# Front FFN of one tile in three chunks, mix sums in any free bank, new instruction orders, and 45 zero matmuls

### What is the reference?

```python
x = x + 0.5 * ffn(layernorm(x))          # silu(x Wg^T) * (x Wu^T), hidden 384, int weights / 127
x = x + attention(layernorm(x))          # 16 query heads, 4 key heads, head size 8, causal softmax,
                                         # layernorm of the output with ln_g, ln_b, then @ Wo + bo
x = x + 0.5 * ffn(layernorm(x))          # the same FFN weights
```

### Which lines change?

The front FFN of tile 3 is done in three chunks (`gate_up.front.3.c`, with its own `silu`, `hmul` and `down` for each) instead of whole. The sums of `mix` have a bank in the order list and take their turn in it as every other step does, so there is no bank set aside for them, and `scores` and `logits` may use banks 6 and 7 as a pair. All four orders are new. The zero matmuls are 45, all in the front: 37 ahead of the first transpose, one between the first two and seven behind the second, where there were 30, none and ten (and one later on).

```diff
@@ PE_ORDER @@
-    warm.25/7 warm.26/7 warm.27/7 warm.28/7 warm.29/7 turn.ln1.1/6 turn.ln1.0/0 warm.30/7 warm.31/7 warm.32/7 warm.33/7
-    warm.34/7 warm.35/7 warm.36/7 warm.37/7 warm.38/7 warm.39/7 turn.ln1.2/6 gate.front.0/0 gate.front.1/1 up.front.0/2
-    up.front.1/3 up.front.2/6 turn.ln1.3/0 gate.front.2/4 down.front.0.0/1 down.front.1.0/5 gate.front.3/4 up.front.3/1
-    down.front.2.0/6 bias.0/0 turn.ln2.0/1 down.front.3.0/4 k.0/6 turn.ln2.1/1 q.0/5 v.0/4 q.1/1 turn.ln2.2/3 k.1/2 q_spread.0/5
...
+    warm.25/7 warm.26/7 warm.27/7 warm.28/7 warm.29/7 warm.30/7 warm.31/7 warm.32/7 warm.33/7 warm.34/7 warm.35/7 warm.36/7
+    turn.ln1.0/6 warm.37/7 turn.ln1.1/0 warm.38/7 warm.39/7 warm.40/7 warm.41/7 warm.42/7 warm.43/7 warm.44/7 gate.front.0/6
+    turn.ln1.2/1 gate.front.1/2 up.front.0/0 up.front.1/3 gate.front.2/6 up.front.2/2 down.front.0.0/1 down.front.1.0/3
+    turn.ln1.3/2 down.front.2.0/1 bias.0/3 gate_up.front.3.1/2 turn.ln2.0/1 gate_up.front.3.0/0 gate_up.front.3.2/3 turn.ln2.1/6
+    q.0/7 k.0/1 q.1/4 k.1/0 turn.ln2.2/6 q_spread.0/5 down.front.3.0/1 down.front.3.1/1 down.front.3.2/1 scores.1.0/23
...
+    logits.4.1/67 scores.13.0/01 logits.4.0/23 mix.2.2/4 mix.2.1/4 mix.3.3/4 scores.13.1/67 mq.5/5 logits.4.2/01 scores.12.1/23
+    mix.3.2/4 mix.4.1/5 logits.5.2/67 logits.5.0/01 scores.12.0/23 mix.3.1/4 mix.3.0/4 mix.2.0/4 mix.4.4/5 scores.14.1/67
...
@@ SCALAR_ORDER @@
-    high.ln1.1 high.ln1.0 gate_weights.0 up_weights.0 high.ln1.2 silu.front.0 down_weights.0 silu.front.1 high.ln1.3
...
+    high.ln1.0 gate_weights.0 high.ln1.1 up_weights.0 high.ln1.2 silu.front.0 silu.front.1 down_weights.0 silu.front.2
+    q_weights.0 high.ln1.3 bo_all.0 turned.ln2.0 silu.front.3.0 turned.ln2.1 q_high.0 silu.front.3.2 k_high.0 q_high.1
+    silu.front.3.1 turned.ln2.2 k_high.1 spread_copy.0 exp_table.0 spread_copy.1 k_high.2 m_rows.0 q_high.2 v_copy.1 m_rows.1
...
@@ VECTOR_ORDER @@
-    stats.ln1.0 aggr.ln1.0 stats.ln1.1 aggr.ln1.1 norm.ln1.0 mean.0 norm.ln1.1 stats.ln1.2 aggr.ln1.2 stats.ln1.3 low.ln1.1
-    low.ln1.0 norm.ln1.2 aggr.ln1.3 low.ln1.2 norm.ln1.3 heads.0 hmul.front.0.0 bias_high.0 hmul.front.1.0 bias_low.0 low.ln1.3
...
+    mean.0 stats.ln1.0 aggr.ln1.0 stats.ln1.1 aggr.ln1.1 norm.ln1.0 stats.ln1.2 norm.ln1.1 aggr.ln1.2 low.ln1.0 stats.ln1.3
+    norm.ln1.2 aggr.ln1.3 low.ln1.1 low.ln1.2 norm.ln1.3 hmul.front.0.0 bq_scaled.0 hmul.front.1.0 hmul.front.2.0
+    residual.front.0 bias_high.0 stats.ln2.0 residual.front.1 aggr.ln2.0 stats.ln2.1 low.ln1.3 aggr.ln2.1 residual.front.2
+    norm.ln2.0 stats.ln2.2 heads.0 norm.ln2.1 aggr.ln2.2 bias_low.0 wo_g.0 hmul.front.3.0 norm.ln2.2 q_low.0 k_low.0
+    hmul.front.3.1 hmul.front.3.2 residual.front.3 rmax.1.0 rmax.0.0 stats.ln2.3 rmax.3.0 aggr.ln2.3 wo_centred.0 rmax.2.0
...
@@ POOL_ORDER @@
-    spread.1 power.ln1.0 power.ln1.1 power.ln1.2 masks.2 masks.0 power.ln1.3 masks.4 pair.0 masks.1 spread.0 v_weights.0
...
+    masks.0 spread.1 power.ln1.0 power.ln1.1 power.ln1.2 masks.2 spread.0 masks.3 power.ln1.3 masks.1 pair.0 v_weights.0
...
-MIX_BANK = 7
...
         return (FREED_BY[kind],) + rest[:2]
     if kind in ("q", "k"):
         return (f"{kind}_high",) + rest if rest[0] in ON_POOL else rest_of(kind, rest[0])
+    if kind == "mix":
+        return ("o_copy", rest[0] // 2)
     return (FREED_BY[kind],) + rest
 
 
 
+FIRST_MIX, LAST_MIX = {}, {}
+for _s in PE:
+    if _s[0] == "mix":
+        FIRST_MIX.setdefault(_s[1] // 2, _s)
+        LAST_MIX[_s[1] // 2] = _s
 SLOT, BEFORE, _last = {}, {}, {}
 for _word, _s in zip(PE_ORDER.split(), PE):
     if "/" in _word:
         _banks = [int(c) for c in _word.split("/")[1]]
         SLOT[_s] = _banks[0]
+        if _s[0] == "mix" and FIRST_MIX[_s[1] // 2] != _s:
+            continue
         BEFORE[_s] = []
         for _b in _banks:
             if _b in _last and _last[_b] not in BEFORE[_s]:
                 BEFORE[_s].append(_last[_b])
             _last[_b] = _s
-MIX_ORDER, FIRST_MIX, LAST_MIX = [], {}, {}
-for _s in PE:
-    if _s[0] == "mix":
-        if _s[1] // 2 not in FIRST_MIX:
-            MIX_ORDER.append(_s[1] // 2)
-            FIRST_MIX[_s[1] // 2] = _s
-        LAST_MIX[_s[1] // 2] = _s
 
 
 def score_parts(t):
@@ -256,7 +258,8 @@
 
             return m_stat[:, blocks, :].rearrange("p t (a c) -> p t a c", a=PAIRS)[:, :, :, M_ROW:M_ROW + IN_PAIR]
 
-        mix_sums = psum[:, MIX_BANK, 0:PAIRS * P]
+        def mix_sums(i):
+            return bank(*FIRST_MIX[i])[:, 0:PAIRS * P]
 
         done = {kind: ctx.enter_context(nc.semaphore(f"{kind}_done")) for kind in KINDS}
         landed = {n: ctx.enter_context(nc.semaphore(f"{n}_landed")) for n in
@@ -473,13 +476,14 @@
                 i = w // 2
                 pe.wait_ge(*after("exp", w, u // 2))
                 pe.wait_ge(*after("v_copy", u // 2))
-                if FIRST_MIX[i] == ("mix", w, u) and i != MIX_ORDER[0]:
-                    pe.wait_ge(*after("o_copy", MIX_ORDER[MIX_ORDER.index(i) - 1]))
+                if FIRST_MIX[i] == ("mix", w, u):
+                    begin("mix", w, u)
+                sums = mix_sums(i)
                 for a in range(PAIRS):
                     rows = probs[w][:, u // 2, a, u % 2, :].rearrange("p (t y z) -> p y t z", t=2, y=2)
                     for y in range(2):
                         r = KB * (2 * a + y)
-                        last = part(mix_sums[r:r + KB, P * (w % 2):P * (w % 2) + P], v_diag[:, u, a, :], rows[:, y, :, :],
+                        last = part(sums[r:r + KB, P * (w % 2):P * (w % 2) + P], v_diag[:, u, a, :], rows[:, y, :, :],
                                     start=(FIRST_MIX[i] == ("mix", w, u)))
                 return last
 
@@ -578,7 +582,7 @@
 
             def o_copy(i):
                 act.wait_ge(*after(*LAST_MIX[i]))
-                return copy(mixed[:, i, :, :].rearrange("p x (t q) -> p x t q", q=KB), mix_sums.rearrange("p (t x q) -> p x t q", x=2, q=KB))
+                return copy(mixed[:, i, :, :].rearrange("p x (t q) -> p x t q", q=KB), mix_sums(i).rearrange("p (t x q) -> p x t q", x=2, q=KB))
 
             run = dict(gate_weights=gate_weights, up_weights=up_weights, down_weights=down_weights, q_weights=q_weights, bo_all=bo_all_, high=high_,
                        turned=turned_, silu=silu, tanh=tanh, q_high=q_high, spread_copy=spread_copy, k_high=k_high, v_copy=v_copy, m_rows=m_rows,
```

More of the change, by code:

```diff
@@ new lines @@
+    turn.ln1.0/6 warm.37/7 turn.ln1.1/0 warm.38/7 warm.39/7 warm.40/7 warm.41/7 warm.42/7 warm.43/7 warm.44/7 gate.front.0/6
+    turn.ln1.2/1 gate.front.1/2 up.front.0/0 up.front.1/3 gate.front.2/6 up.front.2/2 down.front.0.0/1 down.front.1.0/3
+    turn.ln1.3/2 down.front.2.0/1 bias.0/3 gate_up.front.3.1/2 turn.ln2.0/1 gate_up.front.3.0/0 gate_up.front.3.2/3 turn.ln2.1/6
+    q.0/7 k.0/1 q.1/4 k.1/0 turn.ln2.2/6 q_spread.0/5 down.front.3.0/1 down.front.3.1/1 down.front.3.2/1 scores.1.0/23
+    scores.0.0/67 scores.3.0/45 q_spread.1/0 k.2/1 mq.0/6 wo_mean.0/7 scores.2.0/23 scores.6.0/45 scores.7.0/01 q.2/7 v.1/6
@@ new lines @@
+    mq.1/2 v.2/7 turn.ln2.3/6 q_spread.2/3 scores.4.0/01 logits.1.0/67 scores.5.0/45 v.0/2 mq.3/3 q.3/0 scores.8.1/67
+    scores.10.1/45 logits.0.0/23 scores.8.0/01 logits.3.1/67 scores.9.0/45 v.3/2 mq.2/3 q_spread.3/0 scores.9.1/67 logits.2.1/23
+    logits.2.0/45 scores.11.1/01 scores.10.0/67 k.3/2 mq.4/3 logits.3.0/01 scores.11.0/45 mix.0.0/2 mix.1.1/2 mix.1.0/2
+    logits.4.1/67 scores.13.0/01 logits.4.0/23 mix.2.2/4 mix.2.1/4 mix.3.3/4 scores.13.1/67 mq.5/5 logits.4.2/01 scores.12.1/23
+    mix.3.2/4 mix.4.1/5 logits.5.2/67 logits.5.0/01 scores.12.0/23 mix.3.1/4 mix.3.0/4 mix.2.0/4 mix.4.4/5 scores.14.1/67
@@ new lines @@
+    mix.4.2/5 mix.4.3/5 logits.5.1/01 scores.15.1/23 oturn.1/4 oturn.0/6 mq.6/7 mix.4.0/5 mix.5.4/5 mix.5.3/5 logits.6.2/01
+    scores.15.0/23 logits.6.1/67 mix.5.2/5 mix.5.5/5 mix.5.1/5 mix.5.0/5 scores.14.0/01 turn.inner.0/4 logits.6.0/23
+    turn.inner.1/6 oturn.2/7 proj.0/4 proj.1/5 mq.7/6 logits.6.3/01 turn.inner.2/7 logits.7.1/23 mix.6.5/6 mix.6.2/6 mix.6.1/6
+    logits.7.3/01 logits.7.0/45 logits.7.2/23 proj.2/7 mix.6.4/6 mix.6.0/6 mix.7.2/6 mix.6.6/6 mix.7.3/6 mix.6.3/6 mix.7.5/6
+    mix.7.7/6 mix.7.4/6 mix.7.6/6 mix.7.0/6 mix.7.1/6 turn.ln3.0/7 turn.ln3.2/4 turn.ln3.1/5 oturn.3/2 gate.back.0/6 up.back.0/7
@@ L67 @@
+    turn.inner.3/4 gate.back.2/2 proj.3/3 up.back.2/4 up.back.1/6 gate.back.1/5 down.back.0.0/3 turn.ln3.3/2 down.back.2.0/7
+    gate_up.back.3.0/2 gate_up.back.3.2/5 gate_up.back.3.1/4 down.back.1.0/3 down.back.3.0/7 down.back.3.2/7 down.back.3.1/7
 """
 SCALAR_ORDER = """
-    high.ln1.1 high.ln1.0 gate_weights.0 up_weights.0 high.ln1.2 silu.front.0 down_weights.0 silu.front.1 high.ln1.3
-    silu.front.2 silu.front.3 exp_table.0 turned.ln2.0 q_weights.0 turned.ln2.1 q_high.0 k_high.0 v_copy.0 q_high.1 turned.ln2.2
@@ L71 @@
[L71 to L74, removed]
@@ L75 @@
```

(33 more changed lines are left out.)

### What does the profiler show before the change?

How to read it: one execution, slowest core, us unless ns; L and a number is a source line. 1 busy time by engine, 2 the same in 40 slices (tenths; PEclk the granted TensorE clock), 3 DMA queues, 4 the chain that set the end, 5 groups by cost and what they waited for, 6 DMA issues and landing times.

```text
span 61.6 us, 2233 instructions; the slowest of 8 cores (59.7 to 61.7 us)
## 1 busy us (share of the span) xinstructions
PE 55.8 (91%) x823; PEld 41.8 (68%) x823; DVE 47.3 (77%) x130; ACT 39.6 (64%) x82; POOL 22.6 (37%) x57
## 2 busy tenths in 40 slices
PE   1992999999999999999999999999899998888950
PEld 1982899898787675564565645677556975777940
DVE  4258669999765699799999999899763646999740
ACT  2600863458595858789594897858999955735800
POOL 2624899116389899960000000070008220330000
PEclk9999999999999999999999999999999999999998
DMA  0678900000000000000000000000000000000122
GB/s 0 156 81 218 245 13 0 0 0 11 5 0 0 16 0 0 0 5 0 11 0 0 0 11 0 0 0 11 0 0 0 0 11 0 0 0 0 36 64 81
DMA packets 2218, 1.50 MB, mean 24 GB/s; under 512 B 496, under 2 KB 2208, under 8 KB 2208
## 3 DMA queue, kind: packets, MB, share of 16 engines
q1 hardware_dynamic: 2064, 1.29, 9.2%
q10 hardware_dynamic: 144, 0.07, 0.4%
HBM read 1.09 MB, written 0.26 MB: 22 GB/s over the span
## 4 chain that ended last, share of the span: by engine, by line
PE 74%; DVE 8%; issue 7%; ACT 4%; POOL 3%; POOLq 0%; DVEq 0%
PE banks L310 69%; PE banks L342 4%; DVE m_part L698 2%; DVE back_hu L673 2%; ACT probs L577 2%; POOL ln_rstd L808 2%; ACT mixed L581 1%; PE banks L491 1%; DVE ln_xn L650 1%; DVE x_att L723 1%; DVE triples L640 0%; DVE ln_low L655 0%; POOL ident L736 0%; DVE y L678 0%; POOL spread L816 0%
## 5 line engine op out<-in xcount | busy, mean ns | idle before, releaser
L577 ACT ACTIVATE probs<-banks 128x1024 f32<-128x1024 f32 (+1 forms) x20 | 18.2, 942 | 3.1 <-PE banks L310 2.9
L698 DVE TENSOR_REDUCE m_part<-banks 128x4 f16<-128x1024 f32 (+7 forms) x16 | 15.3, 980 | 0.4
L808 POOL TENSOR_TENSOR ln_rstd<-ln_mv,neg_half 128x1 f32<-128x1 f32 x12 | 6.5, 551 | 14.7 <-DVE ln_mv L645 14.7
L310 PE MATMUL banks<-probs,v_diag 128*32 128x128 f32 x288 | 10.4, 277 | 0.0
L310 PEld LDWEIGHTS banks<-probs,v_diag 128*32 128x32 f32 x288 | 7.1, 110 | 2.4 <-issue 1.8
L808 POOL TENSOR_TENSOR inner_rstd<-inner_mv,neg_half 128x1 f32<-128x1 f32 x4 | 2.2, 554 | 16.0 <-DVE inner_mv L645 16.0
L310 PE MATMUL banks<-k_diag,q_rows 64*128 64x512 f16 (+7 forms) x48 | 7.6, 320 | 0.0
L698 DVE TENSOR_REDUCE m_stat<-banks 128x4 f16<-128x256 f32 (+7 forms) x8 | 5.8, 754 | 2.1 <-PE banks L310 2.1
L310 PE MATMUL banks<-q_shifted,k_diag 64*128 64x256 f16 x72 | 7.1, 272 | 0.3 <-ACT probs L577 0.2
L528 ACT CAST ln_high<-banks 128x128 f16<-128x128 f32 x8 | 2.0, 270 | 6.4 <-PE banks L342 6.4
L310 PE MATMUL banks<-warm_zeros 128*128 128x128 f16 x41 | 4.9, 311 | 1.2 <-DVE warm_zeros L595 1.2
(11 more groups left out here) (116 smaller groups left out, 126.9 us busy)
## 6 DMA issues: line engine op xcount, KB each, us to landing
out<-y SPq DMA_DIRECT2D x4, 64.0 KB, 2.0
wg_i<-wg SPq DMA_DIRECT2D x1, 192.0 KB, 4.1
wu_i<-wu SPq DMA_DIRECT2D x1, 192.0 KB, 4.7
wd_i<-wd SPq DMA_DIRECT2D x1, 192.0 KB, 4.9
x_rows<-x SPq DMA_DIRECT2D x1, 128.0 KB, 3.1
bias_f<-bias SPq DMA_DIRECT2D x1, 72.0 KB, 3.8
x_rows<-x ACTq DMA_DIRECT2D x1, 64.0 KB, 3.0
x_rows<-x SPq DMA_DIRECT2D x1, 64.0 KB, 2.7
```

The source lines that it names most:

```text
L310: return mm(ps, w, x, start=start, stop=True, skip_group_check=True)
L577: return activate(probs[w][:, e, :, 0:n, :].rearrange("p a n c -> p a (n c)"), banks("logits", w, e)[:, :, 0:2 * ROWS * n], ACT.Exp)
L698: return v.tensor_reduce(o, banks("scores", t, c)[:, :, 0:WIDE * (z - a)].rearrange("p a (u b k) -> p a b u k", b=IN_PAIR, k=KB), AX.XY, A ...
L808: return g_.tensor_tensor(ln[name]["rstd"][:, i:i + 1], ln[name]["mv"][:, i, 1:2], neg_half[:, :], ALU.pow)
```

### How long did it take before?

| what | value |
|---|---|
| median of 3 runs | 63.98 us (63.66 to 64.05) |
| profiled execution, its own time | 63.49 us |
| its span on the slowest core | 61.6 us (cores 59.7 to 61.7) |
| TensorE matmul busy | 55.8 us (91%), 823 matmuls |
| VectorE busy | 47.3 us (77%) |
| ScalarE busy | 39.6 us (64%) |
| GpSimd busy | 22.6 us (37%) |
| chain that ended last | TensorE 74%, VectorE 8%, issue 7%, ScalarE 4%, GpSimd 3% |

### What happened to the run time?

Run time went down by 4.0%.

The changed kernel takes 61.47 us (median of 4 runs, 60.79 to 61.86) against 64.02 us before (63.66 to 64.14): a ratio of 0.9597, 95% interval 0.9545 to 0.9649, or 2.55 us less. In some executions the cores of one die have a lower granted clock and take several per cent longer; ratios and intervals leave those out, and any execution more than 1.5% above the fastest of its kernel, here the one of 61.86 us.

A forecast was written before the change was run, and what follows sets the result against it. The prediction took TensorE to set the pace from about 6 us to the end. Its terms, 1.05 (pace) + 0.2 (gate) + 0.2 (attention) - 0.2 (VectorE) = 1.25 us won, gave 62.7 us, between 61.6 and 63.9.

The forecast's parts named there:

- The new orders and banks: Attention, TensorE between 12 and 50 us: freeing bank 7 and reordering can win little, as waits are 0.4 us; 0.2 us won.
- the seven extra zero matmuls: Front, ahead of the first transpose: about 0.75 us of unbroken work raises the pace before the first gate; 1.05 us won.
- an earlier first gate: Front: the first gate can start about 0.2 us earlier, as a transpose no longer stands ahead of it.
- 0.2 us off for VectorE: Front: VectorE, full from 8 to 15 us, gives back 0.2 us, although the cast of heads leaves the first product's way.
- Behind the last mix matmul: Tail of the kernel: it keeps its work, with no gain counted.
- a hole of 1.12 us: Front: TensorE idle before 5.75 us, waiting for the first normalised tile; the seven zeros fill most of it.
- Tile 3 in three chunks: Front FFN of tile 3: matmul count kept, some 0.1 us of fixed VectorE time added, mostly hidden.
- The way to a slower kernel that it named, 64.6 us,: Second tile normalised later, pace rises no earlier, attention waits about 0.6 us more; chance 0.10 of over 1% slower.

### Why the prediction came out half as large as the gain

**The new orders and banks: the step that failed.** The prediction gave everything but the seven extra zero matmuls 0.2 us in all: 0.2 us for the reordered attention with the freed bank, 0.2 us for an earlier first gate, 0.2 us off for VectorE, and nothing for the rest. With those seven zeros left out of the changed kernel, it still took 2.5% (1.6 us) less than the kernel before. And with only the zeros rearranged and two casts of VectorE moved in the kernel before, the rest of the change was worth another 2.4% (1.5 us). These 1.5 to 1.6 us from the new orders and banks, of 2.55 us in all, are the main cause of the gain.

**Why it was sized so small: the waits were read as all there is to win.** TensorE was 91% busy and the waits marked for it between 12 and 50 us came to 0.4 us, so the prediction saw little to gain there. But on the core it had read, the stretch from the first down matmul through the last mix matmul shrank from 39.5 to 38.8 us, while the time in it without a matmul in flight went from 0.35 to 0.44 us. All of it came out of the busy time, 39.2 to 38.3 us. A busy TensorE is one with a matmul in flight, and the next one can start later without a row of idle time. Between the kernel before with its front repaired (zeros and casts) and the changed one, the stretch shrank from 40.0 to 38.8 us on every core: 0.4 us less idle time, most of it one wait for a tile of the second norm, and 0.9 us less busy time. Behind the last mix matmul, where the prediction had nothing to win, another 0.2 us came in (8.7 to 8.5 us).

**What in the new orders does it: in part open.** The new order has 47 changes between matmuls with 128x128, 64x128 and 128x32 weights in that stretch, the old one 56. Eight zero matmuls put between steps of another shape cost 0.76 us more than the same eight beside steps of their own, 16 changes more: 0.05 us each on average, and 0.1 us where nothing hides it. At such a place, from a mask matmul to the scores behind it, the starts lay 0.28 us apart instead of 0.03 us, of which the zero matmul itself is 0.07 us. So nine changes fewer are worth 0.4 us (9 x 0.05) to 0.9 us (9 x 0.1), an estimate that covers half or all of the busy time won. That they are the cause of it is not shown alone: splitting six mix runs of the new order made the stretch 1.6 us longer, but gathering them in the old order and the old banks took out 11 changes and only 0.1 us of busy time, while the idle time grew by 2.3 us and the kernel by 2.4 us. The order, the changes of shape and the banks work together, and what the fourth pair of banks for scores and logits is worth alone wasn't tried. The Trainium skill, "TensorEngine Tiling (Array Packing)", Key Properties, says that "Changing tiling mode (not just tile) drains the TensorE"; the 0.28 us instead of 0.03 us agree with it.

**The zeros ahead of the first transpose: needed, and sized well for the kernel, but not by the way described.** The prediction had the seven extra zeros close a hole of 1.12 us, so that the matmuls of the first gates run at the fast pace, for 1.05 us. Without them the changed kernel is about 1.0 us slower (ratio to the kernel before 0.975 instead of 0.960), and three of its eight profiled cores keep the slow pace until 9.8 to 10.3 us. On the core that was read the gain is larger: its first gate moved from 7.61 to 6.88 us, and from there to the first down matmul it takes 2.2 us instead of 3.4 us, together 2.0 us, where the prediction had 1.05 us (1.05 for the pace, 0.2 for the gate, 0.2 off for VectorE). But the length of the hole does not decide. A core with no idle time ahead of the first transpose and 0.5 us ahead of the second stayed slow, and one with 1.02 us ahead of the first was fast right behind it. What shows is the number of zeros: the fast pace was there by 7.4 us on all 64 cores profiled with 37 of them, and came only at 9.7 to 10.3 us on five of the 16 profiled with 30. The hole was misread, too. The kernel before transposes the second tile first; its rows were ready at 5.60 us, those of the first tile at 5.09 us (core 7):

```profile
4.74 0.35 DVE L650 TENSOR_SCALAR ln_xn<-x_rows,ln_mv,ln_rstd 128x128 f32<-128x128 f32 x1 [0.28 <-POOL ln_rstd L808]
...
5.26 0.34 DVE L650 TENSOR_SCALAR ln_xn<-x_rows,ln_mv,ln_rstd 128x128 f32<-128x128 f32 x1
```

The new order takes the first tile first, and without the seven zeros the idle time ahead of the first transpose is already 0 to 0.56 us over the cores, where it was 0.42 to 1.14 us.

**What it left out: that it looked at one core of eight.** Six cores had the fast pace at the gate already and were 0.8 to 2.0 us quicker than the slowest. What is won on the slowest core counts only down to the next one. With the zeros rearranged alone, the kernel before gained only 0.7%, 0.45 us, because five of the eight cores, both slow ones among them, were then held by VectorE.

**VectorE gives some back: right in the old order, not in the new one.** The prediction feared that VectorE, which it had as full from 8 us (the page shows it full from 9.2 us), would not follow, and took off 0.2 us. In the kernel before with the zeros alone it didn't follow: a bias cast of 0.28 us, in front of the second product, took 1.13 us on four cores where GpSimd worked beside it, and the stretch behind grew to 40.4 us; on another core the cast of heads held the first product, and TensorE waited 0.9 us for it. With both casts moved behind the products, about where the changed kernel has them, 0.9% more (0.57 us) came in and the cores became alike. In the changed kernel nothing was given back in the front: from the first gate to the first down matmul it is 1.2 us shorter, where the pace alone was to bring 1.05 us.

**Tile 3 in three chunks: right in what it costs the kernel.** A cost of 0.1 us, mostly hidden, was forecast. With the tile whole again the time is the same within the intervals (ratio 0.954 against 0.960) and the stretch is 0.1 us shorter. VectorE's own part is larger than forecast: three products of 0.28 to 0.29 us against one of 0.55 us, 0.3 us.

**The way to a slower kernel that it named, 64.6 us,** needed a pace that rises no earlier and 0.6 us of new waits in the attention. In the changed kernel's profile all cores had the fast pace by 6.8 us, and between 12 and 50 us no wait of TensorE is marked.

The account, by ratios to the kernel before: zeros 0.7%, casts later 0.9%, all other moves 2.4%, together the 4.0% measured. It depends on the order in which they are added: within the new orders the seven zeros are worth 1.5%. That the forecast of the front for the whole kernel, 1.05 us, comes near the 1.0 us of zeros and casts together is partly luck, as it was 2.0 us on the core that it was worked out from.

### What carries over to other kernels?

Where an engine is nearly always "busy", take the spacing of the starts, not the idle time: the changes of the weights' shape on TensorE (here 47 to 56 of them, 0.05 to 0.1 us each where it was measured) did not show as waits. With eight cores and the time of the slowest, look at all cores first: a repair on the slowest is worth only its distance to the next, until what holds that one is repaired too. And in an engine that works in order, keep small casts that nobody needs yet behind the product that the bound engine waits for.

### What did the hardware show that was not expected?

- The pace of TensorE at the first gate differs from core to core in the same execution, and idle time alone does not explain it. Before, cores with up to 1.02 us of idle time ahead of the first transpose had the fast pace and cores with 1.12 and 1.14 us had not; with seven zeros fewer in the new order, cores with 0.28 us and with none were late. The granted clock read 0.997 to 1.000 on late and on early cores alike.
- A cast on VectorE and a mask select on GpSimd that ran at the same time took 1.13 and 1.29 us, where each takes 0.3 us elsewhere. Why both are so long is open.
- A zero matmul between two steps with 64-row weights put 0.25 us between them, where beside a step of its own shape it took 0.07 us.
